# Last pair of a feed-forward in an order of its own, and the start of the attention behind it shared out anew

### What does this kernel compute?

```python
def bitlinear158(x, w, b):              # first feed-forward
    xq = act_quant(rms_norm(x)); wq = weight_quant(w)     # 8-bit steps, weights -1, 0, 1
    return jnp.einsum('bsd,od->bso', xq, wq) + b
h = gelu(silu(bitlinear158(x, w1, b1)))                   # 512 -> 2048
h = layer_norm(h, ln_g, ln_b)
ffn0 = bitlinear158(h, w2, b2)                            # 2048 -> 512
...
x = x + tanh(g_xattn[0]) * xattn0(layernorm(x), ctx)
x = x + tanh(g_ffn[0])   * ffn0(layernorm(x))
x = x + tanh(g_xattn[1]) * xattn1(layernorm(x), ctx, ctx) # 16 heads, 4 key heads, rope, causal softmax
x = x + tanh(g_ffn[1])   * ffn1(layernorm(x))
```

### Which lines change?

In `ffn0` the loops stop before the last pair (tiles 14 and 15, `END` and `END + 1`), and each engine gets a straight list for it, with the same operations in another order. In `xattn1` the memset of the two constant rows of the keys goes from VectorE to POOL, VectorE makes the `chosen` tables after its early copies instead of before, and of the five early copies VectorE now makes three and ScalarE two instead of two and three.

```diff
--- before.py
+++ after.py
@@ -994,6 +994,7 @@
     HALF = INNER // 2
     TOTAL = BATCH * TILES
     PAIRS = TOTAL // 2
+    END = TOTAL - 2
     HS, H2S = 5, 3
 
     def t(name, shape, dt=fp32):
@@ -1128,7 +1129,7 @@
             dve.wait_ge(g["vec0_loaded"], 16)
             nc.vector.tensor_scalar(b2g[:], b2g[:], gate4[:, 2:3], None, ALU.mult).then_inc(setup, 1)
             dve.wait_ge(vec_loaded, 32)
-            for p in range(PAIRS + 1):
+            for p in range(PAIRS - 1):
                 n = 2 * p
                 entry.centred(dve, p + 2)
                 sloped(n)
@@ -1157,11 +1158,25 @@
                     prep.statistics_end(dve, 0)
                 if p == 6:
                     prep.weighted(dve, 0, 3)
-                if p == 7:
-                    dve.wait_ge(up_done, 2 * TOTAL)
-                    prep.key_parts(dve, 0)
-                    for i in range(TILES):
-                        prep.query_parts(dve, 0, i)
+            sloped(END)
+            residual(END - 2)
+            affine(END)
+            largest(END)
+            integers(END)
+            second_half(END - 1)
+            sloped(END + 1)
+            affine(END + 1)
+            residual(END - 1)
+            second_half(END)
+            largest(END + 1)
+            integers(END + 1)
+            residual(END)
+            dve.wait_ge(up_done, 2 * TOTAL)
+            prep.key_parts(dve, 0)
+            second_half(END + 1)
+            for i in range(TILES):
+                prep.query_parts(dve, 0, i)
+            residual(END + 1)
 
         @block.gpsimd
         def _(pool):
@@ -1216,11 +1231,21 @@
                         prep.turn_keys(pool, 0, i)
                     prep.keys_turned(pool, 0)
                     prep.queries_scale(pool, 0)
-                if 4 <= p < 8:
+                if 4 <= p < 7:
                     prep.turn_queries(pool, 0, p - 4)
                 entry.terms(pool, p + 2)
                 output_bias(n - 1)
                 output_scale(n)
+            deviation(END)
+            output_scale(END - 1)
+            output_bias(END - 2)
+            deviation(END + 1)
+            output_scale(END)
+            prep.turn_queries(pool, 0, TILES - 1)
+            output_bias(END - 1)
+            output_scale(END + 1)
+            output_bias(END)
+            output_bias(END + 1)
             pool.wait_ge(x_ready, TOTAL)
 
         @block.scalar
@@ -1300,12 +1325,29 @@
                 gelu(n + 1)
                 spread(n + 1)
                 first_half(n - 1)
-                if p == 7:
-                    act.wait_ge(up_done, 2 * TOTAL)
-                    prep.keys_again(act, 0)
-                    for i in range(TILES):
-                        prep.query_heads(act, 0, i)
                 gather(n + 3)
+            silu(END, 0)
+            silu(END, 1)
+            gelu(END)
+            squares(END - 2)
+            first_half(END - 2)
+            spread(END)
+            silu(END + 1, 0)
+            squares(END - 1)
+            silu(END + 1, 1)
+            first_half(END - 1)
+            gelu(END + 1)
+            spread(END + 1)
+            squares(END)
+            first_half(END)
+            act.wait_ge(up_done, 2 * TOTAL)
+            prep.keys_again(act, 0)
+            prep.query_heads(act, 0, 0)
+            prep.query_heads(act, 0, 1)
+            prep.query_heads(act, 0, 2)
+            squares(END + 1)
+            first_half(END + 1)
+            prep.query_heads(act, 0, 3)
 
         @block.tensor
         def _(pe):
@@ -1383,6 +1425,24 @@
                 turn_hidden(n - 1, 1)
                 down(n - 1, 0)
                 down(n - 1, 1)
+            up(END + 1, 0)
+            turn_hidden(END - 2, 0)
+            turn_hidden(END - 2, 1)
+            up(END + 1, 1)
+            down(END - 2, 0)
+            turn_hidden(END - 1, 0)
+            down(END - 2, 1)
+            turn_hidden(END - 1, 1)
+            down(END - 1, 0)
+            turn_hidden(END, 0)
+            down(END - 1, 1)
+            turn_hidden(END, 1)
+            down(END, 0)
+            down(END, 1)
+            turn_hidden(END + 1, 0)
+            turn_hidden(END + 1, 1)
+            down(END + 1, 0)
+            down(END + 1, 1)
 
 
 def xattn1(nc, a, ph, sb, ps, sem, g):
@@ -1521,7 +1581,7 @@
         return (early_done, k + 1) if k < EARLY else (tr_done, later(k))
 
     early_ps = [bank[:].bitcast(fp16) for bank in (e_ps[0], e_ps[1], e_ps[2], y_ps, av_ps)]
-    EARLY_BY = ("act", "dve", "act", "dve", "act")
+    EARLY_BY = ("dve", "act", "dve", "act", "dve")
     assert EARLY == len(EARLY_BY)
 
     with nc.Block() as block:
@@ -1602,8 +1662,10 @@
                     if u == TURN + EACH * i:
                         prep.turn_queries(pool, b, i)
 
+            nc.gpsimd.memset(kT[AUG:FULL, :, :, :].bitcast(fp32), ONE_PAIR).then_inc(psetup, 1)
+            pool.wait_ge(psetup, 1)
             nc.gpsimd.memset(pattern[:], 0.0).then_inc(psetup, 1)
-            pool.wait_ge(psetup, 1)
+            pool.wait_ge(psetup, 2)
             for i in range(TILES):
                 nc.gpsimd.memset(pattern[:, i, :].rearrange("p (a c) -> p a c", c=TILES)[:, :, i], 1.0).then_inc(psetup, 1)
             for u in range(END):
@@ -1709,11 +1771,10 @@
                 nc.vector.reciprocal(winv[:], w1_scale[:]).then_inc(winv_ready, 1)
 
             nc.vector.tensor_copy(mask[:], maskf[:]).then_inc(setup, 1)
-            nc.vector.memset(kT[AUG:FULL, :, :, :].bitcast(fp32), ONE_PAIR).then_inc(setup, 1)
-            choices()
             for k in range(EARLY):
                 if EARLY_BY[k] == "dve":
                     early_out(k)
+            choices()
             for u in range(END):
                 if u < UNITS:
                     maximum(u)
@@ -1960,11 +2021,11 @@
                 if u < UNITS:
                     scores(u)
                 if u == LAG:
-                    pe.wait_ge(setup, 2)
+                    pe.wait_ge(psetup, 1)
                 if u == TOTALLED:
-                    pe.wait_ge(psetup, 5)
+                    pe.wait_ge(psetup, 6)
                 if u == EXPANDED:
-                    pe.wait_ge(setup, 6)
+                    pe.wait_ge(setup, 5)
                 if u == PROJECTED:
                     pe.wait_ge(wo_loaded, 16)
                 if 0 <= u - LAG < UNITS:
```

### Where does the old version spend its time?

How to read it: one execution, slowest core, us unless ns; L and a number is a source line. 1 busy time by engine, 2 the same in 40 slices (tenths; PEclk the granted TensorE clock), 3 DMA queues, 4 the chain that set the end, 5 groups by cost and what they waited for, 6 DMA issues and landing times. The chain is left out here.

```text
span 845.8 us, 13637 instructions
## 1 busy us (share of the span) xinstructions
PE 665.4 (79%) x5141; PEld 363.1 (43%) x5174; DVE 644.0 (76%) x978; ACT 610.5 (72%) x814; POOL 387.3 (46%) x493
## 2 busy tenths in 40 slices
PE   8852466885876756769989897989999887888886
PEld 6431123332433323445654564456545533444443
DVE  3689999999999896886894589556634547888884
ACT  3787699898878993588883697479927227777775
POOL 1116535657695774372472156212203416565552
PEclk9976589798989979679999999999999899999999
DMA  8900400000000000622321021122200000100011
GB/s 311 376 5 0 145 4 2 1 0 1 1 0 2 1 0 8 218 69 70 126 74 35 2 70 35 47 70 76 76 1 2 2 34 1 37 27 26 26 38 50
DMA packets 21905, 43.72 MB, mean 52 GB/s; under 512 B 3920, under 2 KB 8528, under 8 KB 21072
## 3 DMA queue, kind: packets, MB, share of 16 engines
q1 hardware_dynamic: 21840, 42.85, 14.8%
HBM read 38.61 MB, written 4.19 MB: 51 GB/s over the span
## 5 line engine op out<-in xcount | busy, mean ns | idle before, releaser
L1660 DVE TENSOR_REDUCE c_nmax<-c_s 128x1 f32<-128x384 f32 (+3 forms) x176 | 108.8, 634 | 83.7 <-PE c_s L1878 83.6
L1778 ACT ACTIVATE c_probs<-c_e 128x512 f32<-128x512 f32 (+1 forms) x176 | 94.5, 558 | 57.1 <-PE c_e L1908 56.0
L1590 POOL TENSOR_TENSOR c_psum<-c_probs 128x1536 f32<-128x1536 f32 x16 | 55.9, 3495 | 155.9 <-ACT c_probs L1778 155.9
L1361 PE MATMUL b_y<-w2q,b_q2T 128*128 128x512 bf16 x254 | 74.2, 445 | 48.8 <-ACT b_q2T L1278 28.7
L2214 PE MATMUL d_gu<-gateq,d_xqT 128*128 128x512 bf16 (+1 forms) x382 | 83.4, 362 | 18.2 <-ACT d_xqT L2139 15.8
L1875 PE MATMUL c_s<-c_kT,c_qaT 96*128 96x128 f16 (+3 forms) x256 | 73.4, 320 | 21.8 <-DVE c_nmax L1660 19.5
L1332 PE MATMUL b_up<-shared,b_xqT 128*128 128x512 bf16 x242 | 70.2, 411 | 3.6 <-ACT hidden L1244 2.5
L1906 PE MATMUL c_e<-c_qaT,c_kT 98*128 98x512 f16 (+3 forms) x256 | 69.8, 307 | 3.6 <-ACT c_qaT L1765 3.6
L1361 PEld LDWEIGHTS b_y<-w2q,b_q2T 128*128 128x128 bf16 x256 | 26.3, 109 | 87.5 <-issue 45.3
L2214 PEld LDWEIGHTS d_gu<-gateq,d_xqT 128*128 128x128 bf16 x384 | 34.9, 98 | 53.2 <-ACT d_xqT L2139 22.7
L1875 PEld LDWEIGHTS c_s<-c_kT,c_qaT 96*128 96x128 f16 x256 | 25.6, 101 | 67.7 <-DVE c_nmax L1660 39.0
(11 more groups left out here) (242 smaller groups left out, 1867.6 us busy)
## 6 DMA issues: line engine op xcount, KB each, us to landing
c_stage<-in_gateT SPq DMA_DIRECT2D x16, 704.0 KB, 4.0
c_stage<-in_downT SPq DMA_DIRECT2D x6, 768.0 KB, 4.4
xs<-in_x SPq DMA_DIRECT2D x4, 1024.0 KB, 15.2
a_w1f<-in_w1T SPq DMA_DIRECT2D x2, 2048.0 KB, 17.2
hidden<-in_w2T SPq DMA_DIRECT2D x2, 2048.0 KB, 21.8
out<-xs SPq DMA_DIRECT2D x16, 256.0 KB, 2.0
b_ln_g<-in_ln_g SPq DMA_DIRECT2D x1, 1024.0 KB, 5.1
b_ln_b<-in_ln_b SPq DMA_DIRECT2D x1, 1024.0 KB, 7.3
```

Source lines behind the costliest of these rows:

```text
L1361: last = nc.tensor.matmul(y_ps[:], q2T[:, n % 2, c, :], w2q[:, c, :], start=(c == 0), stop=(c == IC - 1))
L1590: nc.gpsimd.tensor_tensor(psum[:], region(slot, 0)[:, :, P:], region(slot, 1), ALU.add).then_inc(psum_ready, 1)
L1660: nc.vector.tensor_reduce(nmax[:, G % 2, i, n:n + heads], s_ps[u % 2][:, 0:heads * (i + 1) * P].rearrange("p (n k) -> p n k", n=heads), ax ...
L1778: nc.scalar.activation(probs[:, G % 2, at:at + width], e_ps[fill % 3][:, 0:width], ACT.Exp).then_inc(e_read, 1)
```

### How long did it take before?

| | us |
|---|---|
| median of 3 runs (lowest, highest) | 845.38 (844.04, 846.34) |
| the profiled execution's own time | 847.61 |
| its span | 845.8 |
| busy PE / VectorE / ScalarE / POOL | 665.4 / 644.0 / 610.5 / 387.3 |

### What happened to the run time?

About level: a run takes 0.44% less time than it did.

The changed kernel takes 841.75 us (median; 840.90 to 842.61) where the kernel before took 845.38: ratio 0.9956, 95% interval 0.9943 to 0.9968, so 3.6 us faster.

What follows compares the result with a forecast made beforehand. The first feed-forward's end was taken as bound by VectorE until the last integers, then by a serial tail. Gains of 4 us there and 1 us at the attention's start made 5 us: 840.5 us, range 838.0 to 844.0.

Steps and rivals of the forecast that it cites:

- its two gains: First feed-forward's last pair ends near 331.3 to 331.8, 4 us gained; attention's scores start earlier, 1 us gained.
- The terms of that sum: Feed-forward's end: integers near 323.0, then turning, gathering, matmuls, residual, bias about 7.9; VectorE's list with bias 8.1 to 8.3.
- scores start near 339.5: 1 us gained: Attention's start: key constants filled on POOL, VectorE's copies directly behind PE's turning; scores near 339.5 instead of 340.6.
- both gains should reach the end: After the attention's start: nothing bound to absolute time, so the full 5 us reach the kernel's end, 840.5 us.
- The way to slower: Tiles 14 and 15: PE at lower clock, eight matmuls 3.57 instead of 1.89 us; kernel 848 us; slower 0.06.

### Why was the prediction right in time and wrong in one of its two gains?

The prediction was 840.5 us, in a range of 838.0 to 844.0; the kernel took 841.75. 3.6 us were gained where 4.9 were forecast: 4 us from the first feed-forward's last pair, which came, and 1 us from the attention's start, which did not.

**Main cause of the gain: the last pair's own order.** With only that order, and the attention as before, the kernel took 841.69 us, ratio 0.9946 (0.9931 to 0.9961); with only the attention's part it took 845.26 us, ratio 0.9992 (0.9978 to 1.0007). The block's last part, from the first VectorE operation of tile 14 to the last bias, shrank from 34.0 us (32.6 in another profile of the old order) to 30.2 (29.5 to 29.8 in four more profiles of the new one). The mechanism is the one forecast: tile 14 is turned and projected while VectorE still works on tile 15, so that only tile 15's turning, gathering, projection, residual and bias stand behind the last integers.

**The terms of that sum.** Predicted: integers 1.8 us later, then a tail of 8.1 to 8.3 us instead of 14.5, 4 us in all. (Added up as written, 323.0 and these tails end the block at 331.1 to 331.3 us; the forecast put 331.3 to 331.8.) Measured: integers 2.3 us later counted from the same operation, tail 8.41 us, 3.78 us in all. What was moved ahead of the last integers cost 1.6 us, and the integers operation itself, for which the sum had nothing, 0.7 more: it took 2.01 us instead of 1.29, beside POOL's bias of tile 13, which the new order puts there. In all five profiles of the new order it took 2.01 to 2.30 us and ended 1.07 to 1.09 us behind that bias; in the three of the old order POOL stood idle beside it, and it took 1.28 to 1.29. That the tail fits the forecast of 8.1 to 8.3 us is luck: in the changed kernel's profile VectorE's second operation of the key parts, begun 0.03 us behind POOL's bias of tile 14, took 1.79 us, and so VectorE's list bound the end: the last residual starts at 328.21 us straight behind the query parts, and PE had finished at 327.60. In the four other profiles it began 0.14 us ahead of that bias and took 0.71 to 0.72 us, the tail was 7.7 us, and in three of them the last residual waited 0.2 us for PE.

**It takes more than the most visible wait.** Before, ScalarE stood idle for 3.36 us until POOL had finished the last rotated query, ahead of tile 14's sum of squares and gather. With the kernel before and only that ScalarE work moved behind tile 14's, the kernel took 844.20 us, ratio 0.9988 (0.9974 to 1.0002): PE still waited 8.57 us for tile 13's gather, which stood behind the last gelu, and took up tile 14 only then.

**The step that failed: "scores start near 339.5: 1 us gained. Afterwards nothing is bound to absolute time, so both gains should reach the end."** The scores are PE's first products of the attention; they were forecast 3.3 us after its first instruction instead of 4.4. Two things cap that start, and the forecast had neither.

First, PE's clock. Ahead of the scores PE turns five blocks (40 transposes), and the forecast took this at the length it had before, the first 24 in 1.51 us. In the changed kernel they took 2.76 us, after 3.37 us in which PE had done nothing, and the scores started 4.77 us after the attention's first instruction instead of 4.44 before. With 40 unused transposes put into that gap, which left PE 0.66 us of idle time, the 24 took 1.51 us again and the scores started after 3.38 us, 1.06 us sooner than before: the predicted microsecond at the scores, at full clock (2.4 GHz; the granted clock was 1.00 there, and 0.50, 1.2 GHz, during the 2.76 us). The Trainium skill, page "TensorE: Matmul & The Clock Gate", section "What's actually happening", says that the clock is set by how busy PE has been recently; the runs agree so far, as the first 24 transposes took 1.51 us with 0.66 us idle ahead of them and 2.24 to 2.77 us in four of the six profiles with 2.9 to 3.4 us idle ahead. It is not the gap alone: with the same gap of 2.88 us it was 1.51 us in one profile and 2.48 in another.

Second, a load. With PE at full clock the time was still 841.49 us: VectorE waited 2.72 us for the second batch's keys, which it squares as the first step of their preparation. Their load is issued third, behind 1 MB of output weights and 256 KB of values, and landed 8.8 us after the attention's first instruction, where 7.1 to 7.4 were usual; why it came later in this run stays open. In the kernel before, the same load landed 0.3 us before VectorE came to it (issue at 337.12 us, 6.2 us to landing, squares at 343.62), so the trace had shown that little more than 0.3 us could be gained there with the load where it was; in the changed kernel it landed 0.1 us before. As no engine had waited, it was in no list of waits. With that load issued first and PE kept busy, VectorE did not wait, the squares came at 5.96 us instead of 7.35, and the kernel took 839.25 us. The trace shows both caps gone. In the times the clock's part is shown: with the load first, the four runs with the transposes (838.01 to 840.16 us) all lie below the five without (840.37 to 842.06). The load's part is not: with PE kept busy, 0.9936 (0.9921 to 0.9951) with the load first against 0.9943 (0.9926 to 0.9959) with it third.

The other half of the step, that nothing afterwards is bound to absolute time, is not shown: with the load first, the transposes brought the squares 3.3 us sooner in one profile each, and the median 1.6 us. Whether and where the rest is lost stays open.

**The way to slower.** It was said that PE might fall to the lower clock for tiles 14 and 15, and the kernel then take 848 us. It did so in part: tile 14's sixteen matmuls took 5.31 us at a granted clock of 0.68 (3.63 with the pair's order alone, at 1.00), tile 15's 3.83. Tile 14's projection ended at 322.03 us, 0.15 us behind the last integers, so that its residual waited 0.25 us. In the same profile the key parts came just behind POOL's bias instead of just ahead of it, and the tail was 8.41 us instead of 7.7; that the wait moved them there is likely, but one profile does not show it. Even so it is 0.7 us, and not the 6 us that were feared.

### What carries over to other kernels?

A software pipeline whose late stages run one step behind ends in a serial tail; give the last step an order of its own in which the late stages of one tile stand in front of the next tile's long operations on every engine, and count the new tail as the longest engine list, not as the sum of waits removed. Look also at what the other engines will do beside each operation of that list: here POOL's bias beside VectorE's integers cost 0.7 to 1.0 us of the 4. Ahead of forecasting a gain at the start of a stage, look for loads that land just before they are used: they are in no list of waits, and they cap what can be gained. And a matrix engine that idled before a stage may run its first work at half its rate, so a time read there from one profile holds only for the clock of that profile.

### What did the runs show of the hardware that was not expected?

VectorE's cast of the mask (128 x 128, fp32 to bf16) took 0.25 us in the kernel before and 1.84 to 1.85 us in every profile where POOL filled the key constants at the same time (a memset of 2 x 2048, 1.80 us). In the changed kernel POOL's began at 330.79 us and ended at 332.59, the cast began at 330.83 and ended at 332.68. The Trainium skill, page "SBUF — State Buffer", section "Who interferes with whom", says that a cast on VectorE can need the port pair shared with GpSimd, and that the one that comes second is blocked for the whole of the other's instruction; the ends, 0.09 us apart, agree. It was not on the path here: with PE at full clock the scores started after 3.38 us in spite of it.

On the path it was another pair: VectorE's last integers (128 x 2048, fp32) took 2.01 to 2.30 us instead of 1.29 in all five profiles in which POOL's bias (128 x 512, fp32, with two inputs) had begun 0.04 to 0.34 us ahead of them. And of VectorE's subtraction in the key parts and the next of these biases, the one that began second was the longer one by far: 1.79 us instead of 0.71 for VectorE's, begun 0.03 us behind, or 1.70 to 1.71 us instead of 1.26 for POOL's, begun 0.14 us behind.
